# Moving the product of P and V to the head of each TensorE step of a causal attention stage

## The diff under test

The block that does the product of P and V of tile t - 21 now stands first in a TensorE step, ahead of the scores of tile t and of the memory row. The transposes stay last. Nothing else is changed: the same instructions, waits and increments, and no other engine's program is touched.

```
     def tensor_attn(e, b, t):
         T = NT * b + t
+        x = t - DIST
+        if 0 <= x < NT:
+            h, J, kt = TILES[x]
+            N = 16 * b + 4 * h + J
+            X = NT * b + x
+            if x % 40 == 0:
+                e.wait_ge(ld_hv[h % 2], 16 * (2 * b + h // 2 + 1))
+            e.wait_ge(p_lo, X + 1)
+            pp, vv = pt[X % 4], hb_v[h % 2]
+            vo_ = 514 * kt
+            for jj in range(max(0, kt - 4 * J), 4):
+                if kt == 0:
+                    if N % 16 == 0:
+                        e.wait_ge(d_c12, 4 * (10 * b + 5) + jj + 1)
+                    else:
+                        e.wait_ge(d_ev, 4 * (N - 1) + jj + 1)
+                acc = pb[4 + jj]
+                last = kt == 4 * J + jj
...
+            inst.then_inc(pe_pv, 1)
         if t < NT:
             h, J, kt = TILES[t]
...
                 inst.then_inc(pe_am, 1)
-        x = t - DIST
-        if 0 <= x < NT:
...
-            inst.then_inc(pe_pv, 1)
         for n in range(16):
```

More of the change, by code:

```diff
@@ L1691, in tensor_attn @@
         T = NT * b + t
+        x = t - DIST
[16 more added lines that the diff above has]
+                last = kt == 4 * J + jj
+                e.matmul(acc[:, 0:257], pp[:, jj * 128:jj * 128 + 128],
+                         vv[:, vo_:vo_ + 257], start=(kt == 0), stop=False,
+                         skip_group_check=True)
+                e.matmul(acc[:, 0:256], pp[:, jj * 128:jj * 128 + 128],
+                         vv[:, vo_ + 258:vo_ + 514], start=False, stop=False,
+                         skip_group_check=True)
+                inst = e.matmul(acc[:, 0:257],
+                                pp[:, 512 + jj * 128:512 + jj * 128 + 128],
+                                vv[:, vo_:vo_ + 257], start=False, stop=last,
+                                skip_group_check=True)
+            inst.then_inc(pe_pv, 1)
         if t < NT:
```

## The program it belongs to

```
x = x + attention(layernorm(x)); x = x + ffn(layernorm(x))
# attention, per head
aw   = where(causal, q @ k.T, min);  p = softmax(aw);  attn = p @ v
A_mem = (elu(q)+1) @ mem / ((elu(q)+1) @ z + 1e-06)
out  = sigmoid(beta) * A_mem + (1 - sigmoid(beta)) * attn
out  = out @ Wo.T + bo
# ffn, one W1, W2 per core
h2 = (x @ W1.T + b1) @ W2.T + b2
```

## The kernel as it stood

| | |
|---|---|
| median of 3 runs | 2832.16 us (2827.23 to 2844.26) |
| the profiled execution | 2839.45 us, span of its slowest core 2837.7 us |
| TensorE busy | 2688.9 us, 95% |
| VectorE, ScalarE, GpSimd busy | 61%, 44%, 53% |
| granted TensorE clock, mean of a core | 0.989 to 0.993 |
| scores, P and V, in the attention stages (core 0) | 810 to 1300 us and about 1960 to 2490 us |

### One profiled run, no edit

One profiled execution on the slowest core, in us unless ns is written; L12 is line 12 of the kernel. 1 busy time (PEld: TensorE's weight loads), 2 busy tenths in 40 slices (PEclk: granted clock), 3 DMA queues, 4 the chain that ended last, 5 costly groups with the idle time before them and its releaser, 6 DMA issues.

```text
span 2837.7 us, 49858 instructions; the slowest of 8 cores (2809.4 to 2837.7 us)
## 1 busy us (share of the span) xinstructions
PE 2688.9 (95%) x14643; PEld 1453.3 (51%) x14896; DVE 1732.6 (61%) x2426; ACT 1260.3 (44%) x2377; POOL 1499.7 (53%) x1188
## 2 busy tenths in 40 slices
PE   8989899999998999989999899999999999989999
PEld 3434444444446666765444344444457767654444
DVE  6777855455236667766796763553145565677983
ACT  5543244254245556664332153253246666653321
POOL 3446655276226556767785473384224334468762
PEclk9999999999999999999999999999999999999999
DMA  8899778748965344255767788557752321348576
GB/s 227 224 246 237 223 205 237 213 158 233 247 201 168 115 145 121 90 161 172 230 201 210 227 236 261 171 170 202 214 173 98 108 87 46 93 147 253 185 209 176
DMA packets 184313, 519.50 MB, mean 183 GB/s; under 512 B 20336, under 2 KB 36976, under 8 KB 160368
## 3 DMA queue, kind: packets, MB, share of 16 engines
q1 hardware_dynamic: 184048, 516.30, 61.9%
HBM read 357.79 MB, written 158.43 MB: 182 GB/s over the span
## 4 chain that ended last, share of the span: by engine, by line
PE 69%; DVE 9%; DMA 8%; issue 7%; POOL 3%; ACT 3%; SPq 1%; DVEq 1%; ACTq 0%; POOLq 0%
PE pb L1659 15%; PE pb L1661 15%; PE pb L1657 15%; PE pb L1709 9%; PE pb L1760 3%; PE pb L1763 3%; PE pb L1766 3%; DVE s L1490 2%; DMA ws<-fob 2%; PE pb L1566 2%; DMA w1f<-w 2%; DMA ws<-pob 1%; DMA fsb<-wvt 1%; DVE bacc L1155 1%; POOL pt L1915 1%
## 5 line engine op out<-in xcount | busy, mean ns | idle before, releaser
L1657 PE MATMUL pb<-op,wrg 128*128 128x512 bf16 x1690 | 643.3, 381 | 25.4 <-POOL op L1845 12.4
L1659 PE MATMUL pb<-op,wrg 128*128 128x512 bf16 x1695 | 645.2, 381 | 2.3 <-issue 0.4
L1661 PE MATMUL pb<-op,wrg 128*128 128x512 bf16 x1695 | 645.2, 381 | 1.7
L1915 POOL TENSOR_TENSOR pt<-s,pt 128x512 bf16<-128x512 f32 (+1 forms) x320 | 351.6, 1101 | 463.6 <-ACT s L1091 463.3
L1845 POOL TENSOR_TENSOR op<-g,op 128x512 bf16<-128x512 f32 x272 | 370.1, 1379 | 222.7 <-ACT op L1038 222.7
L1709 PE MATMUL pb<-hbq,hbk 128*128 128x512 bf16 (+3 forms) x1838 | 391.5, 349 | 12.2 <-DVE mx L1482 6.2
L1566 PE MATMUL pb<-w2b,w1r 128*128 128x512 bf16 x1506 | 337.5, 384 | 35.3 <-POOL w2b L1817 19.9
L1760 PE MATMUL pb<-hbv,pt 128*128 128x257 bf16 x1088 | 298.9, 275 | 37.8 <-DVE mix L1511 27.3
L1763 PE MATMUL pb<-hbv,pt 128*128 128x256 bf16 x1088 | 300.2, 276 | 0.0
L1766 PE MATMUL pb<-hbv,pt 128*128 128x257 bf16 x1088 | 298.2, 274 | 0.0
L1657 PEld LDWEIGHTS pb<-op,wrg 128*128 128x128 bf16 x1728 | 169.7, 98 | 235.0 <-issue 35.0
(11 more groups left out here) (138 smaller groups left out, 4343.7 us busy)
## 6 DMA issues: line engine op xcount, KB each, us to landing
wrg<-ws SPq DMA_DIRECT2D x140, 1024.0 KB, 7.0
ws<-fob SPq DMA_DIRECT2D x84, 256.0 KB, 10.0
v_s<-vo SPq DMA_DIRECT2D x64, 257.0 KB, 4.1
hbv<-v_s SPq DMA_DIRECT2D x8, 2056.0 KB, 10.7
w1f<-w SPq DMA_DIRECT2D x32, 512.0 KB, 7.4
w2f<-w2t SPq DMA_DIRECT2D x64, 256.0 KB, 8.2
bnt<-x SPq DMA_DIRECT2D x32, 512.0 KB, 6.8
g<-xt SPq DMA_DIRECT2D x32, 512.0 KB, 12.5
```

Of the source, the lines that this page charges most:

```text
L1657: e.matmul(acc[:], lh, rh, start=(fresh and c == 0), stop=False, skip_group_check=True)
L1659: e.matmul(acc[:], lh, rl, start=False, stop=False, skip_group_check=True)
L1661: inst = e.matmul(acc[:], ll, rh, start=False, stop=(c == 3), skip_group_check=True)
L1915: e.tensor_tensor(pt[X % 4][:, 512 + q0:1024], sb[x % NS][:, q0:512], pt[X % 4][:, q0:512], op=OP.subtract).then_inc(p_lo, 1)
```

## Measured

Run time went up by 4.3%.

Four undisturbed executions took 2953.32 to 2961.51 us, against 2832.16 us for the kernel before: ratio 1.0432, interval 1.0388 to 1.0476. That is about 122 us lost. (The median of the four timed executions, 3047.2 us, holds two in which one half of the chip ran at a lower clock; every comparison here leaves out such executions, or that half of the chip.)

What follows compares the result with a forecast made beforehand. The prediction took TensorE to bound the attention stages. It added 72 us for the low part of P and 15 us for evictions, about 85 us, took off 10 for merging waits, and forecast 2907 us, range 2862 to 2950.

Steps and rivals of the forecast that it cites:

- TensorE bounds the stages, and the change only moves deadlines: Attention stages: a full-tile TensorE step takes 2.63 us, scores 1.30 plus four times 0.33; the change adds no work.
- The chain of copy, two exponentials and subtraction, about 3.2 us, no longer hides, and costs 0.7 us in every second full step, 72 us: ScalarE and GpSimd making P's low part: 3.2 us against 2.63 less 0.16 us; 9 us per head, 8 heads.
- The eviction costs 0.5 us for 30 groups, 15 us: VectorE's eviction before a new query group, already 27.3 us in 25 waits, loses a score tile and a short product.
- I take off 10 us for waits that merge: Across the attention stages: about 85 us of added waits, less 10 us for existing waits that merge.
- VectorE did not wait for the product, so an earlier product frees nothing: VectorE in the attention stages: it was not waiting for P times V, so the earlier product brings no gain.
- The other way that the prediction had allowed for: Attention stages: slack absorbs the chain and earlier-released evictions shorten the 27.3 us of waits, giving 2815 us.

## Afterwards

### Why the prediction had the direction right and the size too small

**The main cause.** Two results of other engines were needed one score tile earlier, and neither engine's program was changed to deliver them earlier. On core 3, TensorE's waits ahead of the product of P and V grew by 47 us for the low part of P (9.8 to 57.1) and by 47 us for the eviction of the last group's accumulators (23.6 to 70.7). With both producers moved forward in their own programs (ScalarE's exponentials ahead of its copy, VectorE's eviction at the head of its step), and the product still at the head of the TensorE step, the kernel came back to 0.9983 of before (0.9961 to 1.0005). So the loss lay in what the other engines delivered late, not in TensorE's new order. (What the two reorderings would do to the kernel before was not run.)

**"TensorE bounds the stages, and the change only moves deadlines": right.** The matmuls of the two attention stages are the same, and 119.2 of the 129.8 us by which core 3 grew lie in those stages, 92.0 us of it as idle TensorE.

**"The chain of copy, two exponentials and subtraction, about 3.2 us, no longer hides, and costs 0.7 us in every second full step, 72 us": the mechanism right, the waits put too high.** A row of after shows 3.01 us from the end of the scores, with a short copy, to the start of the product. The waits came in 100 of the 320 products, as often as forecast (72 us at 0.7 us make 103), but a wait was 0.57 us long on average, and the term measured 47 us. With ScalarE's exponentials moved ahead of its copy the ratio fell from 1.0432 to 1.0154, 79 us of a 2832 us kernel. That is close to 72 us, but by luck: the edit gave back these waits, 9 us of the eviction waits (70.7 to 61.9) and 16 us of TensorE's busy time (924.4 to 908.4 in the two stages), which the forecast of this term did not hold.

**"The eviction costs 0.5 us for 30 groups, 15 us": this step failed.** The mechanism was right and the term was too small by a factor of three: the waits grew by 47 us on core 3, and with the eviction at the head of VectorE's step the ratio fell from 1.0432 to 1.0167, 75 us. The prediction had named the lost lead, a score tile and a short product, 1.30 + 0.33 = 1.63 us, and then put in 0.5 us. But there was little slack: 26 of the 30 groups waited for the eviction already before the change. The mean growth was 1.57 us for each group, close to the whole lost lead. By single groups it was between 0 and 4.05 us: at the last group of either sequence, whose step has no scores, 0.16 and 0.11 us, which bears out the lead as the cause; at the four groups that had not waited before, 1.35 to 3.0 us. The mean was 1.9 us in the first attention stage and 1.3 us in the second. What makes a wait grow by more than the lost lead is not shown; VectorE is busier in the first stage (329 us, against 262 us in the second).

**What a wait costs beside its own length: left out, and this failed too.** The sum held waits only. TensorE's busy time in the two stages grew by 27.2 us on core 3 with the same matmuls. Part is the drain ahead of a gap: a matmul of this product is busy for 0.27 us while the next one starts 0.11 us after it, so each wait shows 0.16 us more; the number of these waits rose from 35 to 137 on core 3, about 16 us. Another part is the clock. In the second attention stage the granted clock was 1.00 over the stage before the change. After it, it fell four times there (columns as in a table by stage: stretch, length, busy times, clock, DMA); two of the falls:

```profile
2401.90:2421.90 20.00, 17.85 (x128) 12.42 (x126) 12.64 (x37) 11.23 (x27) 5.20 (x6) 0.91 0.38 131
2481.90:2501.90 20.00, 17.40 (x113) 11.72 (x112) 9.27 (x19) 10.07 (x21) 6.09 (x5) 0.91 0.08 27
```

Ahead of the first of these falls, from 2407.5 to 2411.0 us, TensorE had waited 0.41, 0.16 and 1.54 us. A mean of 0.91 is a mix of the two levels, 2.4 and 1.2 GHz. In stretches of 10 us the clock that is missing sums to 6.8 us over the stage, which is an estimate of this part. Other waits brought no fall; with 3.16 of 10 us idle the clock stayed at 1.00:

```profile
2161.90:2171.90 10.00, 6.84 (x55) 4.90 (x54) 7.34 (x19) 4.64 (x11) 2.73 (x3) 1.00 0.00 1
```

So which waits bring a fall is not shown. With both producers moved forward the stage is at 1.00 again and its TensorE busy time at 443.6 us (443.1 before, 460.6 after).

**"I take off 10 us for waits that merge": the overlap is there, and did not save the sum.** The two cures alone gave 79 and 75 us, together 127 us, so the two losses do overlap. But the waits in the trace are what is left after any overlap, and they grew by 94 us, not by 75.

**"VectorE did not wait for the product, so an earlier product frees nothing": right.** The other way that the prediction had allowed for, evictions that come earlier and shorten TensorE's waits for them, did not happen: no group's wait became shorter. The eviction stands behind the maximum of the newest scores in VectorE's program; put ahead of it, with the product still at the head of the TensorE step, the eviction waits fell to 16.1 us, below the 23.6 us of before.

**The sum.** 2907 us was forecast, 75 us lost, range 2862 to 2950; undisturbed executions took 2953 to 2962 us, about 122 us lost. On core 3, which grew by 130 us, the terms came out so: the low part of P 47 us instead of 72, the eviction 47 instead of 15, nothing taken off instead of 10, TensorE's busy time 27 us instead of nothing, and 11 us outside the two stages, which nothing here explains (they sum to 132; the stages' other idle time fell by 2). The first term was too high and the others too low, and the eviction and the busy time made the miss.

### What to carry to other kernels

In a pipeline of engines that run fixed programs, moving a consumer forward takes its whole lead from every producer that it waits for, and an engine that works in order brings its result only after everything that stands ahead of it in its step. List each semaphore that the moved block waits for, and compare the producer's path with the lead that is left. For a result that is already waited for in the profile, do not count on slack: here the mean wait grew by 1.57 us for a lost lead of 1.63 us, though single ones grew by 0 to 4.05 us. Add what each gap costs in busy time, here 27 us beside 94 us of waits. To move the block safely, move its producers forward too, or let it take an older tile.

### What the runs showed of the hardware that was not expected

The same VectorE subtraction took 0.55 us for 128x384 at 2403.60 and 1.41 us for the smaller 128x256 at 2406.57, when the GpSimd subtraction of 1.16 us had begun at 2406.55:

```profile
2403.60 0.55 DVE L1490 TENSOR_TENSOR s<-s,mb 128x384 f32<-128x384 f32 x1
...
2406.55 1.16 POOL L1915 TENSOR_TENSOR pt<-s,pt 128x512 bf16<-128x512 f32 x1 [3.12 <-ACT s L1091]
2406.57 1.41 DVE L1490 TENSOR_TENSOR s<-s,mb 128x256 f32<-128x256 f32 x1
```

Where no GpSimd operation ran beside it, the 128x256 subtraction took 0.41 to 0.42 us (17 instances in the two stages of core 3 after the change); with one beside it, 7 of 13 took 1.13 us or more. So VectorE's path to the eviction is lengthened by the very operation that makes the low part of P. The Trainium skill, "GPSIMD Engine Reference", in its table of specifications, says that GpSimd shares its SBUF interfaces with VectorE and contends with VectorE instructions that have two SBUF inputs; this subtraction has two, and the rows agree. No run here shows what share of the eviction waits this makes.
